# An LSTM scan on eight cores: the low parts x_lo and wh_lo made by VectorE instead of GpSimd

**Profile.** The page is one execution under the profiler, slowest core; times in us unless marked ns, Lnnn a source line. Parts: engine busy times, 40 slices in busy tenths (PEclk is TensorE's granted clock), DMA queues, the critical chain, the costliest instruction groups (busy, mean ns, idle before and its releaser), DMA issues.

```text
span 183.5 us, 6618 instructions; the slowest of 8 cores (178.1 to 183.5 us)
## 1 busy us (share of the span) xinstructions
PE 157.2 (86%) x2574; PEld 130.1 (71%) x2574; DVE 122.5 (67%) x605; ACT 95.5 (52%) x428; POOL 43.6 (24%) x78
## 2 busy tenths in 40 slices
PE   6972984689999999999999999999999999999910
PEld 2350352457777777799889888988988898898810
DVE  1145678996588887778866676667667666766770
ACT  3064453345677776756465456545545644555430
POOL 1360759950000000010110111011032323223320
PEclk9999589555999999999999999999999999999995
DMA  4894000000000000000000000000000100101100
GB/s 79 242 210 170 0 4 2 2 0 4 0 4 0 0 5 0 4 5 0 4 5 0 4 4 4 2 4 5 4 0 5 59 4 4 63 4 57 32 29 14
DMA packets 2485, 4.74 MB, mean 26 GB/s; under 512 B 528, under 2 KB 1040, under 8 KB 2448
## 3 DMA queue, kind: packets, MB, share of 16 engines
q1 hardware_dynamic: 2448, 4.27, 8.6%
HBM read 3.22 MB, written 1.05 MB: 23 GB/s over the span
## 4 chain that ended last, share of the span: by engine, by line
PE 46%; DVE 33%; ACT 7%; DMA 5%; issue 3%; SPq 3%; DVEq 0%
PE psum L560 25%; PE psum L489 15%; DVE c L752 9%; DVE prod L746 9%; DVE prod L741 7%; ACT sig_if L449 6%; DMA wh_raw<-Wh 5%; DVE h_hi L719 3%; PE psum L552 3%; PE psum L482 2%; PE psum L513 1%; SPq L297 1%; ACT tanh_c L458 1%; SPq L298 1%; DVE xw_lo L654 1%
## 5 line engine op out<-in xcount | busy, mean ns | idle before, releaser
L560 PE MATMUL psum<-h_hi,wh_hi 128*128 128x64 f16 x880 | 57.9, 197 | 10.8 <-DVE h_hi L719 10.8
L449 ACT ACTIVATE sig_if<-psum 128x128 f32<-128x128 f32 x110 | 30.8, 281 | 46.3 <-PE psum L560 46.2
L560 PEld LDWEIGHTS psum<-h_hi,wh_hi 128*128 128x128 f16 x880 | 42.8, 100 | 16.7 <-DVE h_hi L719 16.6
L741 DVE TENSOR_TENSOR prod<-sig_if,c 128x64 f32<-128x64 f32 x110 | 26.3, 239 | 32.1 <-ACT sig_if L449 32.0
L560 PE MATMUL psum<-h_hi,wh_lo 128*128 128x64 f16 x576 | 46.3, 192 | 0.0
L372 POOL TENSOR_TENSOR h_f<-sig_o,tanh_c 128x64 f32<-128x64 f32 x37 | 13.2, 357 | 108.9 <-ACT tanh_c L458 108.9
L458 ACT ACTIVATE tanh_c<-c 128x64 f32<-128x64 f32 x110 | 26.2, 254 | 22.0 <-DVE c L752 13.5
L560 PE MATMUL psum<-h_lo,wh_hi 128*128 128x64 f16 x576 | 36.2, 194 | 0.0
L560 PEld LDWEIGHTS psum<-h_hi,wh_lo 128*128 128x128 f16 x576 | 31.5, 97 | 0.0
L552 PE MATMUL psum<-xw_hi,eye_scaled 128*128 128x192 f32 (+1 forms) x108 | 29.8, 310 | 0.0
L719 DVE SCALAR_TENSOR_TENSOR h_hi<-sig_o,tanh_c 128x64 f16<-128x64 f32 x108 | 23.0, 226 | 9.5 <-ACT tanh_c L458 9.5
(11 more groups left out here) (81 smaller groups left out, 169.4 us busy)
## 6 DMA issues: line engine op xcount, KB each, us to landing
wx_raw<-Wx SPq DMA_DIRECT2D x2, 512.0 KB, 7.7
x_sb<-x SPq DMA_DIRECT2D x2, 512.0 KB, 8.4
wh_raw<-Wh SPq DMA_DIRECT2D x4, 256.0 KB, 9.8
y<-y_sb SPq DMA_DIRECT2D x3, 256.0 KB, 3.0
y<-y_sb SPq DMA_DIRECT2D x1, 128.0 KB, 2.2
y<-y_sb SPq DMA_DIRECT2D x2, 64.0 KB, 1.6
eye_sb<-eye SPq DMA_DIRECT2D x1, 64.0 KB, 8.9
bias_sb<-bias SPq DMA_DIRECT2D x1, 4.0 KB, 9.6
```

The source lines that it names most:

```text
L449: nc.scalar.activation(sig_if[:, m].rearrange("p f c -> p (f c)"), gate_psum(m)[:, 0:2 * COLS], ACT.Sigmoid, scale=unscale).then_inc(s_sig ...
L560: done = nc.tensor.matmul(gate_psum(bank)[:, at * COLS:(at + 1) * COLS], weights[:, k, r], state[:, k, start:start + COLS], start=False, s ...
L741: nc.vector.tensor_tensor(prod[:, m, F], sig_if[:, m, F], c[:, m, state], ALU.mult).then_inc(s_prod[m], 1)
```

**Timings so far.**

| what | value |
|---|---|
| time, median of 3 runs | 185.68 us (183.85 to 185.98) |
| profiled execution | 185.71 us; span of its slowest core, core 7, 183.5 us |
| spans of the cores | 178.1 to 183.5 us |
| busy on core 7 | PE 157.2 us (86%), DVE 122.5 (67%), ACT 95.5 (52%), POOL 43.6 (24%) |
| chain that ended last, by engine | PE 46%, DVE 33%, ACT 7%, DMA 5% (wh_raw<-Wh), issue 3%, SPq 3% |
| POOL in 40 slices of 4.59 us (busy tenths) | 1360759950000000010110111011032323223320 |
| granted TensorE clock in the same slices | 9999589555999999999999999999999999999995 |

**Task.**

```python
def reference(x, cond_1024, L0_cond_Wx, L0_cond_Wh, L0_cond_b):
    # x: (32, 256, 256), h0 = cond_1024: (32, 256), Wx, Wh: (256, 1024), b: (1024,)
    def _L0_cond_ref(x, h0, Wx, Wh, b):
        Hdim = h0.shape[1]
        xW = jnp.einsum('ntd,dg->ntg', x, Wx) + b
        def step(carry, xw_t):
            prev_h, prev_c = carry
            a = xw_t + prev_h @ Wh
            i = jax.nn.sigmoid(a[:, :Hdim])
            f = jax.nn.sigmoid(a[:, Hdim:2 * Hdim])
            o = jax.nn.sigmoid(a[:, 2 * Hdim:3 * Hdim])
            g = jnp.tanh(a[:, 3 * Hdim:])
            next_c = f * prev_c + i * g
            next_h = o * jnp.tanh(next_c)
            return ((next_h, next_c), next_h)
        c0 = jnp.zeros_like(h0)
        _, hs = jax.lax.scan(step, (h0, c0), jnp.swapaxes(xW, 0, 1))
        return jnp.swapaxes(hs, 0, 1)
    return x + _L0_cond_ref(x, cond_1024, L0_cond_Wx, L0_cond_Wh, L0_cond_b)
```

**Patch.** x_lo of the half of x that is used first is subtracted by VectorE in the prologue, the other half in steps 2 and 3. wh_lo is made by VectorE in eight pieces of 256 columns, one in each of steps 4 to 11, by one operation that scales wh_raw and subtracts wh_hi; before, GpSimd scaled wh_raw in place and then subtracted. GpSimd keeps wx_lo, one x_hi and the parts of h0 in the prologue. The wait for wh_lo counts eight pieces instead of two.

```diff
--- before.py
+++ after.py
@@ -88,6 +88,8 @@
 FULL_FROM = {next(s.t for s in MAIN if not s.coarse): REGIONS,
              next(s.t for s in MAIN if not s.coarse and s.place < HALF): 2 * REGIONS}
 LAST_SWEEP = len(PLAN) - 1
+WLO_PIECES = 8
+WLO_AT = 4
 W_PIECES = 2 * BLOCKS
 CUT_BY_DVE = 2
 
@@ -215,7 +217,6 @@
         s_wxhi = {e: sem(f"wx_hi_by_{e}") for e in ("dve", "act")}
         s_wxlo = sem("wx_lo_ready")
         s_whi = {e: sem(f"wh_hi_by_{e}") for e in ("dve", "act")}
-        s_wscaled = sem("wh_scaled")
         s_wlo = sem("wh_lo_ready")
         s_h0 = sem("h0_split_steps")
         s_xhi = [[sem(f"x_hi{half}{k}_ready") for k in range(BLOCKS)] for half in range(2)]
@@ -322,13 +323,6 @@
             nc.gpsimd.memset(h_lo[:].bitcast(I32), 0).then_inc(s_zero, 1)
             nc.gpsimd.memset(c[:], 0.0).then_inc(s_zero, 1)
 
-            def rest_x(half):
-
-                for k in range(BLOCKS):
-                    pool.wait_ge(s_xhi[half][k], 1)
-                    nc.gpsimd.tensor_tensor(x_lo[:, k, places(half)], x_sb[:, places(half), k], x_hi[:, k, places(half)].bitcast(F32),
-                                            ALU.subtract).then_inc(s_xlo[half], 1)
-
             def rest_wx(k):
 
                 pool.wait_ge(s_wxhi["dve"], k + 1)
@@ -352,16 +346,6 @@
             nc.gpsimd.tensor_copy(h0_parts[:, 1], h0_rest[:, :]).then_inc(s_h0, 1)
             pool.wait_ge(s_h0, 4)
             nc.gpsimd.tensor_tensor(h0_parts[:, 2], h0_rest[:, :], h0_parts[:, 1], ALU.subtract).then_inc(s_h0, 1)
-            rest_x(1)
-            rest_x(0)
-
-            for k in range(BLOCKS):
-                pool.wait_ge(s_whi["dve"], k + 1)
-                if k:
-                    pool.wait_ge(s_whi["act"], 1)
-                nc.gpsimd.tensor_scalar(wh_raw[:, k], wh_raw[:, k], w_scale[:, 0:1], None, ALU.mult).then_inc(s_wscaled, 1)
-                pool.wait_ge(s_wscaled, k + 1)
-                nc.gpsimd.tensor_tensor(wh_lo[:, k], wh_raw[:, k], wh_hi[:, k], ALU.subtract).then_inc(s_wlo, 1)
             def run(steps):
 
                 for s in steps:
@@ -533,7 +517,7 @@
                     if half == 0 and not full:
                         done = initial(tile, ((1, wh_hi),))
                     elif half == 0:
-                        pe.wait_ge(s_wlo, BLOCKS)
+                        pe.wait_ge(s_wlo, WLO_PIECES)
                         done = initial(tile, ((PARTS, wh_hi), (PARTS - 1, wh_lo)))
                     done.then_inc(s_tile if full else s_coarse_tile, 1)
 
@@ -647,6 +631,21 @@
                 to, projection = coarse_copy(tile, part)
                 nc.vector.tensor_scalar(to, projection, bias_sb[:, r:r + 1], None, ALU.add).then_inc(s_coarse["dve"], 1)
 
+            def rest_x(half, k):
+
+                dve.wait_ge(s_xhi[half][k], 1)
+                nc.vector.tensor_tensor(x_lo[:, k, places(half)], x_sb[:, places(half), k], x_hi[:, k, places(half)].bitcast(F32),
+                                        ALU.subtract).then_inc(s_xlo[half], 1)
+
+            def rest_wh(piece):
+
+                k, part = divmod(piece, WLO_PIECES // BLOCKS)
+                regions = slice(part * BLOCKS, (part + 1) * BLOCKS)
+                dve.wait_ge(s_whi["dve"], BLOCKS)
+                dve.wait_ge(s_whi["act"], 1)
+                nc.vector.scalar_tensor_tensor(wh_lo[:, k, regions], wh_raw[:, k, regions], w_scale[:, 0:1], wh_hi[:, k, regions],
+                                               ALU.mult, ALU.subtract).then_inc(s_wlo, 1)
+
             def rest_tile(tile):
 
                 half, r, full = TILES[tile]
@@ -680,6 +679,8 @@
                 dve.wait_ge(s_tanh_c[m], 1)
                 nc.vector.scalar_tensor_tensor(own(h_hi, m), sig_o[:, m], H_SCALE, tanh_c[:, m], ALU.mult, ALU.mult).then_inc(s_hi[m], 1)
 
+            rest_x(1, 0)
+            rest_x(1, 1)
             largest(0, 0)
             largest(0, 1)
             largest(1, 0)
@@ -779,6 +780,11 @@
                         nc.vector.tensor_copy(x_hi[:, 0, places(0)], x_sb[:, places(0), 0]).then_inc(s_xhi[0][0], 1)
                     if t == 2:
                         copy_coarse(4, REST_OF_HALF)
+                        rest_x(0, 0)
+                    if t == 3:
+                        rest_x(0, 1)
+                    if WLO_AT <= t < WLO_AT + WLO_PIECES:
+                        rest_wh(t - WLO_AT)
                     for tile in tiles_done(t, full=False):
                         if (tile, WHOLE) in COPIES["dve"]:
                             copy_coarse(tile, WHOLE)
```

**Effect.** Faster: a run takes 3.8% less time than it did.

| | before | after |
|---|---|---|
| time, median | 185.83 us (183.85 to 187.38, 4 runs) | 178.49 us (176.97 to 181.49, 4 runs) |
| ratio | | 0.9616, 95% interval 0.9569 to 0.9662 |
| profiled execution: slowest core | 183.5 us (core 7) | 176.3 us (core 0) |
| spans of the cores | 178.1 to 183.5 us | 171.6 to 176.3 us |

The change made the kernel 3.8% faster. The ratio is taken over the fast runs alone; in the run of 181.49 us the cores 0 to 3 had a granted clock of 0.80 to 0.86, against 0.97 to 0.98 on the others. The page of the kernel after, core 0, its slowest core: engines, slices, and the chain that ended last by line.

The account below looks back on a forecast made before the run. Behind the prologue a serial recurrence bounds the kernel, with VectorE held by GpSimd in steps 2 to 5. Terms: 185.7 - 6.2 (holds) + 0.4 (added work) = 179.9 us; predicted 179.8 us, range 177.6 to 182.4.

Parts of the forecast that it names:

- The sign: Whole kernel: faster, with chances of 0.85 faster by over 2%, 0.12 within 2% and 0.03 slower.
- the main mechanism: Coarse steps 2 to 5: GpSimd holds VectorE, a 0.22 us product takes 1.32 us, TensorE waits and its clock halves.
- the place: Coarse steps 2 to 5, from the first gate matmul of step 2 to that of step 6, 17.77 us before.
- One reading of the prediction: At GpSimd's scalings and subtractions of wh_raw: VectorE's short operation ends where GpSimd's ends.
- Steps 2 to 5: Without the holds four steps need between 9.6 and 13.9 us; expected 2.9 us each, 11.6 us, so 6.2 us less.
- the lower bound of 2.41 us: Price of a step in steps 2 to 5 at full clock, from a later step with seven projection products.
- The added work in the steps: VectorE's added operations fit behind h_hi in steps 2 to 5; in 8 to 11 each overflows about 0.1 us, together 0.4.
- The prologue: Two x_lo placed there cost nothing on the slow cores, as VectorE waits for transfers of Wh.
- The strongest opposite case of the prediction: Prologue x_lo held by wx_lo delay Wh's reductions, clock stays low, 5.6 us of VectorE work on the chain: about 187 us.

**Why the prediction held, and where its steps missed.**

The prediction was 179.8 us, with a range of 177.6 to 182.4 us; the kernel took 178.49 us. The sign, the main mechanism and the place were right. That the sum came so close is partly luck: steps 1 to 5 gained 2.3 us more than was forecast, and the prologue and the steps behind step 20, at nothing in the sum, lost 0.7 us each.

**The main cause.** The gain comes from VectorE no longer being held by GpSimd. In steps 1 to 4, VectorE's operations of 64 columns, which take 0.22 us, had lasted up to 2.15 us on core 7 when they began during a subtraction by GpSimd or at the start of a scaling. With the low parts made by VectorE and GpSimd running its old operations in addition, for nobody, the holds came back and the kernel took 187.16 us; with GpSimd filling a spare tile for as long a time instead it took 179.81 us, and no product of VectorE exceeded 228 ns. So what is done with the results of GpSimd does not matter, nor that it is busy, but that it reads SBUF while VectorE has two inputs there. The Trainium skill, SBUF — State Buffer, section "Who interferes with whom", states this rule: a VectorE instruction with two SBUF inputs contends with a GpSimd instruction that reads SBUF, "not with one that only writes it". These two runs agree, by 2.15 us beside a reading operation and at most 0.228 us beside a fill.

One reading of the prediction was wrong here. It said that VectorE's short operation ends where GpSimd's ends, at the scalings of wh_raw as at the subtractions. At the subtractions it does, 0.08 us later. A scaling held VectorE only at its start; core 7 before:

```profile
29.08 2.88 POOL L362 TENSOR_SCALAR wh_raw<-wh_raw,w_scale 128x1024 f32<-128x1024 f32 x1
...
29.25 1.19 DVE L752 TENSOR_TENSOR c<-prod 128x64 f32<-128x64 f32 x2
...
31.69 0.23 DVE L741 TENSOR_TENSOR prod<-sig_if,c 128x64 f32<-128x64 f32 x1 [0.30 <-ACT sig_if L449]
```

The first of the two additions of c, which are one row here, ends 1.23 us after the scaling began, and a product late in the same scaling takes its usual 0.23 us. It was so on all eight cores; why, no run shows.

**Steps 2 to 5: mechanism right, size too small.** The prediction put them at 2.9 us each, between 2.41 us at full clock and 3.47 us at half clock, and so 6.2 us less in all. They took 9.61 us from gate matmul to gate matmul on core 7, 2.40 us each, and 8.16 us less. The term had allowed for a clock that stays low in part; the granted clock of the stretch rose from 0.66 to 1.00. Before, TensorE had been idle for 2.6 us ahead of step 3 and the clock fell to half after that; without the holds its longest wait there is 0.5 us. Of the 8.16 us on core 7, the holds make up most: the six held operations of steps 2 to 4 add up to about 7.7 us over their usual durations. The clock shows by itself in step 5, which had no hold: it took 3.47 us at half clock on core 7. On core 0 of the same kernel the clock was back by then, and the step took 2.17 us (a view by windows: its window and length, busy us of PE, PEld, DVE, ACT and POOL with their instructions, granted clock, DMA share, GB/s):

```profile
36.40:38.57 2.17, 2.10 (x27) 1.35 (x27) 1.95 (x10) 1.83 (x9) 0.00 (x0) 1.00 0.00 0
```

So the lower bound of 2.41 us, read from a step with seven products of the projection, was not the price of these steps, which have four. That they ended at 2.40 us is a coincidence: 2.17 us, and VectorE's added work on top.

**The added work in the steps: a step that failed.** In steps 2 to 5 it was to fit behind h_hi, and in each of steps 8 to 11 to overflow by 0.1 us. It came out the other way round. The 9.61 us of steps 2 to 5 are 0.9 us more than four times 2.17 us, an estimate of what the added operations cost there. With the 7.7 us of holds and 1.3 us for the clock in step 5 (3.47 against 2.17 us) it gives 7.7 + 1.3 - 0.9 = 8.1 us of the measured 8.16 us. In step 5, where a piece of wh_lo now stands ahead of a copy of 512 columns, the step took 2.42 us, and TensorE waited 0.34 us for h_hi at its end. In steps 8 to 11 they cost nothing: TensorE is busy throughout, and from gate matmul to gate matmul pass 2.40 us as before, although VectorE is without idle time ahead of its product. The same step on core 7, first before, then after:

```profile
49.03:51.43 2.40, 2.40 (x29) 1.91 (x27) 1.44 (x9) 1.84 (x9) 0.00 (x0) 1.00 0.00 0
```

```profile
39.39:41.79 2.40, 2.40 (x30) 1.91 (x27) 2.21 (x11) 1.80 (x9) 0.00 (x0) 1.00 0.00 0
```

A piece of wh_lo was put at 0.4 us and took 0.48 us, an x_lo at 0.75 us and took 0.68 us where nothing held it.

**Step 1: not in the sum.** The first x_lo of GpSimd already fell into step 1. It took 3.25 us on average over the cores and takes 2.17 us, which is 1.1 us more gain.

**The prologue: a step that failed.** The two x_lo placed there were to cost nothing on the slow cores, as VectorE waits for transfers of Wh. They took 3.5 us in place of the 1.3 us that two of them take elsewhere, as the second was held by GpSimd's subtraction for wx_lo (2.51 us). That set the end of the prologue on nearly every core: from wx_hi to eye_coarse 7.8 to 8.4 us, where it had been 5.4 to 8.5 us, 0.7 us more on average. With them moved to steps 2 and 3 the stretch took 5.7 to 8.5 us; on two cores, where it still took 8.4 and 8.5 us, the forecast holds. On the slowest core of the profiled execution after, which is slow because its last piece of Wx landed late (wx_hi ended at 12.98 us, at 9.7 to 11.3 us on the others), no wait for Wh was left to hide them: the stretch took 7.9 us, and 7.3 us on the slowest core of the kernel with them moved. So the change keeps one case of the very hold that it removes. In whole time the move gave 176.73 instead of 178.49 us, with overlapping intervals; its effect on the slowest core is likely, not settled.

**Not foreseen: 0.7 us behind step 20.** The full steps, which the change does not touch, took 94.5 us instead of 93.8 us, on all cores, always in the same four steps: 22, 31, 39 and 48 took 0.28, 0.06, 0.23 and 0.16 us more. Timeline of step 22, which took 2.94 us instead of 2.66 us, core 7 after:

```profile
76.77 0.23 DVE L729 SCALAR_TENSOR_TENSOR h_lo<-h_f,h_hi 128x64 f16<-128x64 f32 x1 [0.18 <-issue]
...
77.04 0.14 PEld L544 LDWEIGHTS psum<-h_lo,wh_hi 128*128 128x128 f16 x3 [0.27 <-DVE h_lo L729]
```

VectorE waits there for nothing that the profile shows ("issue"), and TensorE then waits for h_lo. Three more kernels with VectorE's longer program, two with other work on GpSimd and one with the x_lo elsewhere, show the same 94.5 us. That the longer program moves the places where VectorE is short of instructions would fit, but no run took it apart. On core 7 a transfer of instructions (queue q14) falls into each of the four steps, but also into step 36 and, in the kernel before, step 32, which took the usual 2.66 us: the cause stays open.

The sum of the stretches by their means, -1.1 - 7.4 - 0.4 - 0.1 + 0.7 + 0.7 = -7.6 us, is near the 7.8 us by which the mean span of the cores fell. The strongest opposite case of the prediction, about 187 us by a held x_lo, a low clock and 5.6 us of exposed VectorE work, had one true part: the hold in the prologue came, but the clock rose, and of the added work only some 0.9 us lay on the path. Its 5.6 us were summed wrongly too: four x_lo and eight pieces are 6.2 us at the prediction's own prices, and 6.6 us at the measured ones.

**What to carry to other kernels.**

Before work is moved to GpSimd because it is idle, look at what VectorE does at that time: here some 12.8 us of GpSimd work off the path, put back with nobody waiting for it, lengthened four steps from 9.9 to 17.8 us. In a trace the sign is a short VectorE operation that begins just behind a long GpSimd operation and lasts until that ends, or for its first part. The same low parts made by VectorE itself, in twelve short pieces behind its last result of a step, were cheaper: they cost nothing in steps where TensorE was busy throughout, and some 0.2 us each where it was not. When such work is moved, check each new place for the GpSimd operations that remain beside it.

**What the runs showed of the hardware.**

- A GpSimd fill, which reads nothing, left VectorE's operations with two inputs in SBUF alone (x_lo of 512 columns 0.68 us, products 0.22 us, all beside the fill), but held a one-input fp32 CAST of 512 columns for 2.04 us instead of 0.42 us. Which kinds of operation hold each other is thus a matter of the pair, not of one side. The Trainium skill, SBUF — State Buffer, section "Who interferes with whom", counts copies and casts among the operations that can take the pair of ports shared with GpSimd; the 2.04 us agree.
- VectorE's reductions of wh_raw were not held: beside GpSimd's subtraction for wx_lo one took 0.69 us in the kernel before, against 0.67 us without it.
- The order counts. In the kernel before, all of VectorE's operations with two inputs in SBUF that began up to 0.3 us ahead of a GpSimd subtraction took at most 0.23 us; all that began 0.02 us or more behind one were held, such as the product at 26.63 us on core 7, which began 0.03 us behind and lasted 1.32 us. Recorded starts do not settle every case: with GpSimd's operations put back, ten operations that began 0.12 to 0.26 us behind were not held.
- A GpSimd scaling of 1024 columns (wh_raw times one number for each row, 2.88 us) held VectorE only at its start: the one operation that it held ended some 1.2 us after the scaling began, and those that began later took their usual time.
